# A two-layer graph kernel: one of 56 edge tiles fetched row by row from other queues, and two tiles of each window split in two

## The chip, the cores and the metric

The kernel runs on one core of a Trainium2 chip. The metric is device time in microseconds (us): the median before is 4029.43 us over 3 runs (4026.69 to 4031.82). One execution was profiled; its trace spans 4034.2 us, and that execution took 4036.0 us. Engines are named as in the profile: PE (TensorE matmul), PEld (TensorE weight load), DVE (VectorE), ACT (ScalarE), POOL (GpSimd), SP (SyncE, which only issues DMAs). SPq and ACTq are the instructions of those engines' queues that issue DMAs.

## The reference

Two graph layers, then a residual and a normalization, all in float32, with 12,500 nodes and 200,000 edges sorted by destination:

```
h = (1+eps1)*x + segment_sum(x[src], dst);  h = relu(h@W1a + b1a);  h = relu(h@W1b + b1b)   # x: 12500 x 256, h: 12500 x 512
g = (1+eps2)*h + segment_sum(h[src], dst);  g = relu(g@W2a + b2a);  y = g@W2b + b2b          # y: 12500 x 256
out = layernorm(x + y)
```

## The kernel before

**Tiles.** The sorted edges are cut into windows of 14 tiles of 128 edges (TILES = 14). Four windows make a round (56 tiles); 28 rounds cover the edges (ROUNDS). Both layers run over all rounds: layer index 0 gathers rows of `x` (256 floats, 1 KB), index 1 rows of `hidden` (512 floats, 2 KB). Below they are the first and the second layer.

**Gathers (POOL, gather_window, line 369).** For each tile POOL issues one indirect DMA (line 381) that fetches 128 rows by the tile's source indices into a slot of `rows`, a ring of two windows. A slot is free once PE has summed the tile that was there two windows earlier; POOL waits for that by groups of three or four tiles (`groups_summed`), and for the last group also for `shared_used`, because the last tile of a window is used once more by the window after it.

**Sums (PE, sum_window, line 462).** DVE turns the destination indices of a window into 15 one-hot matrices (build_onehot, lines 695 and 699). PE multiplies each one-hot matrix with its tile of rows and adds up in one bank of `sum_ps`: first the last tile of the window before (line 469, the shared tile), then the 14 tiles (line 475), each when its rows have landed. A float32 product of 128x128 with 128x256 or 128x512 appears in the trace as two PE instructions. DVE then forms `z` = scaled own rows + sum (line 747).

**Dense products.** Two windows (a half round, 256 nodes) are taken together. First layer: PE transposes z (line 488), ACT copies it to `zT` (line 577), PE sums the next window, then computes both dense products (line 499) with ACT's relu between them and after them (line 587), sums one more window, and computes the last product (line 522, W2a applied ahead of the second aggregation, so the second layer aggregates h@W2a); ACT copies the two results to `staged` (line 595) and SP stores them to `hidden`. Second layer: after its sum PE transposes, ACT applies relu (line 580), PE computes the last product, DVE and ACT normalize (lines 761 to 775, 600, 604), SP stores to `out`.

**SP (lines 232 to 365).** In program order, each round: source and destination indices of the windows (lines 235, 239; each waits until the window four back is summed), own rows (line 260), stores of finished windows (line 294, each waiting for the store before it), in the second layer residual rows. For own rows and stores a node number is read from SBUF into a register (value_load, lines 258 and 292) and checked. Engines run in program order; what an engine issues after a wait waits too.

## Time and profile before

| what | value |
|---|---|
| median of 3 runs | 4029.43 us (4026.69 to 4031.82) |
| profiled execution / its span | 4036.0 us / 4034.2 us |
| PE busy | 3739.7 us, 93% |
| POOL busy | 3000.1 us, 74% |
| DVE busy | 1032.5 us, 26% |
| ACT busy | 476.0 us, 12% |
| DMA: bytes read / written | 683.43 MB / 44.04 MB |
| TensorE clock granted | 0.991 of full (2.4 GHz) |

Busy time counts executing instructions only; issuing a DMA on SP or ACT isn't counted. A matmul's end is modelled, so PE's busy share is an upper figure. POOL's 3000 us are its 3136 gathers.

### The profile page before, as it was taken

The page shows a single profiled execution, that of the slowest core. Times are in us where ns is not written, and L with a number is a line of the kernel's source. Part 1 is how long each engine was busy: PE and PEld are TensorE (multiplying, and loading weights), DVE is VectorE, ACT ScalarE, POOL GpSimd, SP SyncE. Part 2 cuts the span into 40 slices and gives each one's busy share as a digit, 9 for nine tenths or more (in the row PEclk, how much of TensorE's full clock was granted, in tenths as well). Part 3 has the DMA queues.
Part 4 walks back from the last instruction along what each step waited for, and adds up shares of the span by engine and source line. Part 5 has one row for each costly group of instructions (what it writes and reads, how often), then busy time and mean ns, then how long its engine had stood idle before and what let it go on. Part 6 is the DMA issues. An engine that isn't in the chain of part 4 may idle for free.

```text
span 4034.2 us, 45896 instructions
## 1 busy us (share of the span) xinstructions
PE 3739.7 (93%) x12100; PEld 2161.5 (54%) x12100; DVE 1032.5 (26%) x4357; ACT 476.0 (12%) x1010; POOL 3000.1 (74%) x3145
## 2 busy tenths in 40 slices
PE   5999999999999999999989999999999999999998
PEld 4666666666666666666634444444444444444443
DVE  3221222222122222212113223332322333232232
ACT  0111111111111111111100000000000000000001
POOL 6777777777777777777567777777777777777775
PEclk9999999999999999999999999999999999999999
DMA  5444444444444444444377787877778787877876
GB/s 155 123 124 130 126 130 126 130 123 124 130 126 132 126 130 123 124 130 126 99 217 236 234 246 232 247 233 241 237 236 243 233 248 232 242 237 235 243 233 176
DMA packets 350353, 727.96 MB, mean 180 GB/s; under 512 B 125970, under 2 KB 169602, under 8 KB 350332
## 3 DMA queue, kind: packets, MB, share of 16 engines
q0 software_dynamic: 200704, 616.76, 52.5%
q1 hardware_dynamic: 145898, 107.82, 8.6%
q10 hardware_dynamic: 3730, 3.15, 0.2%
q8 instruction: 7, 0.11, 0.0%
q14 instruction: 14, 0.11, 0.0%
HBM read 683.43 MB, written 44.04 MB: 180 GB/s over the span
## 4 chain that ended last, share of the span: by engine, by line
POOL 57%; issue 18%; PE 18%; DMA 4%; POOLq 1%; ACT 1%; DVE 0%; SPq 0%; ACTq 0%; DVEq 0%
POOL rows L381 57%; PE a_ps L499 9%; PE sum_ps L475 7%; DMA rows<-in_x,src_idx 3%; PE b_ps L522 1%; POOLq L374 1%; DMA rows<-hidden,src_idx 1%; PE sum_ps L469 0%; ACT aT L587 0%; DMA before_cut<-in_dst 0%; POOLq L378 0%; DMA dst_idx<-in_dst_tiles 0%; SPq L250 0%; PE b_ps L520 0%; POOLq L376 0%
## 5 line engine op out<-in xcount | busy, mean ns | idle before, releaser
L475 PE MATMUL sum_ps<-rows,onehot 128*128 128x256 f32 (+1 forms) x6272 | 2252.9, 500 | 198.6 <-DMA rows<-in_x,src_idx 117.8
L381 POOL DMA_INDIRECT rows<-hidden,src_idx x1568 | 1498.1, 955 | 514.8 <-issue 473.1
L381 POOL DMA_INDIRECT rows<-in_x,src_idx x1568 | 1500.7, 957 | 486.8 <-issue 449.4
L475 PEld LDWEIGHTS sum_ps<-rows,onehot 128*128 128x128 f32 x6272 | 1131.0, 190 | 1281.3 <-DMA rows<-hidden,src_idx 495.4
L747 DVE SCALAR_TENSOR_TENSOR z<-own,own_scale,sum_ps 128x256 f32<-128x256 f32 (+1 forms) x224 | 137.4, 614 | 2706.8 <-PE sum_ps L475 2518.1
L699 DVE TENSOR_SCALAR onehot<-iota,dst_rel 128x128 f32<-128x128 f32 x3375 | 697.5, 298 | 8.0
L499 PE MATMUL a_ps<-aT,w1b_s 128*128 128x256 f32 x1792 | 401.7, 382 | 31.6 <-ACT aT L587 31.6
L522 PE MATMUL b_ps<-w2a_s,hT 128*128 128x512 f32 x896 | 393.8, 592 | 0.6 <-ACT hT L587 0.6
L499 PEld LDWEIGHTS a_ps<-aT,w1b_s 128*128 128x128 f32 x1792 | 335.9, 190 | 97.5 <-ACT aT L587 54.1
L522 PEld LDWEIGHTS b_ps<-w2a_s,hT 128*128 128x128 f32 x896 | 170.2, 190 | 191.3 <-issue 187.5
L522 PE MATMUL b_ps<-w2b_s,hT 128*128 128x256 f32 x896 | 225.0, 394 | 0.0
L499 PE MATMUL a_ps<-zT,w1a_s 128*128 128x256 f32 x896 | 217.9, 399 | 0.7 <-ACT zT L577 0.7
L499 PEld LDWEIGHTS a_ps<-zT,w1a_s 128*128 128x128 f32 x896 | 176.9, 203 | 34.9 <-ACT zT L577 1.0
L522 PEld LDWEIGHTS b_ps<-w2b_s,hT 128*128 128x128 f32 x896 | 162.1, 191 | 55.2 <-issue 37.5
L587 ACT ACTIVATE aT<-a_ps,b1a_s 128x256 f32<-128x256 f32 x224 | 106.3, 474 | 644.5 <-PE a_ps L499 644.5
L469 PE MATMUL sum_ps<-rows,onehot 128*128 128x256 f32 (+1 forms) x444 | 180.0, 487 | 0.0
L580 ACT ACTIVATE hT<-t_ps,b2a_s 128x256 f32<-128x256 f32 x224 | 94.2, 471 | 618.5 <-PE t_ps L488 618.5
L600 ACT ACTIVATE std<-var_eps 128x2 f32<-128x2 f32 x56 | 11.4, 203 | 1196.0 <-DVE var_eps L770 1196.0
L595 ACT ACTIVATE staged<-b_ps 128x512 f32<-128x512 f32 x112 | 66.9, 597 | 685.2 <-PE b_ps L522 685.2
L587 ACT ACTIVATE hT<-a_ps,b1b_s 128x256 f32<-128x256 f32 x224 | 106.2, 474 | 327.1 <-PE a_ps L499 327.1
L488 PEld LDWEIGHTS t_ps<-ident,z 128*128 128x128 f32 x672 | 78.6, 141 | 103.8 <-issue 58.0
L488 PE MATMUL t_ps<-ident,z 128*128 128x128 f32 x672 | 112.6, 283 | 22.8 <-ACT hT L580 22.2
(58 smaller groups left out, 498.4 us busy)
## 6 DMA issues: line engine op xcount, KB each, us to landing
hidden<-staged SPq DMA_DIRECT2D x112, 256.0 KB, 2.6
own<-hidden SPq DMA_DIRECT2D x112, 256.0 KB
rows<-in_x,src_idx POOLq DMA_INDIRECT x1568, 2.8
rows<-hidden,src_idx POOLq DMA_INDIRECT x1568, 3.8
own<-in_x SPq DMA_DIRECT2D x112, 128.0 KB
resid<-in_x SPq DMA_DIRECT2D x112, 128.0 KB, 3.6
out<-staged SPq DMA_DIRECT2D x112, 128.0 KB, 3.4
dst_idx<-in_dst_tiles SPq DMA_DIRECT2D x225, 7.5 KB
```

The lines of the kernel that those rows point to most:

```text
L374: pool.wait_ge(groups_summed, w * NG + g + 1)
L381: pool.indirect_dma_start(out=rows[:, slot, 0:F_TAB[layer]], out_offset=None, in_=table[layer][0:N_NODES, :], in_offset=bass.IndirectOffse ...
L469: nc.tensor.matmul(into, onehot[:, j % 2, 0, :], rows[:, slot, 0:F], start=True, stop=False).then_inc(shared_used, 1)
L475: mm = nc.tensor.matmul(into, onehot[:, j % 2, 1 + t, :], rows[:, slot, 0:F], start=(t == 0 and not shared), stop=(t == TILES - 1))
L488: mm = nc.tensor.transpose(into[:, j * P:(j + 1) * P], z[:, j0 + j, k * P:(k + 1) * P], ident[:, :])
L499: mm = nc.tensor.matmul(a_ps[:, m % 2, 0:NODES_H], w[:, k, m * P:(m + 1) * P], inT[:, k, :], start=(k == 0), stop=(k == blocks - 1))
L522: mm = nc.tensor.matmul(into, hT[:, k, j * P:(j + 1) * P], w_last[layer][:, k, :], start=(k == 0 and layer == 0), stop=(k == MB - 1))
L580: nc.scalar.activation(hT[:, k, :], t_ps[:, k % 2, 0:NODES_H], ACT.Relu, bias=b2a_s[:, k:k + 1]).then_inc(t_read, 1)
L587: nc.scalar.activation(to[:, m, :], a_ps[:, m % 2, 0:NODES_H], ACT.Relu, bias=bias[:, m:m + 1]).then_inc(a_read, 1)
L595: nc.scalar.activation(staged[:, j0 + j, :], b_ps[:, j, :], ACT.Copy).then_inc(b_read, 1)
L699: nc.vector.tensor_scalar(onehot[:, slot, t, :], iota[:, :], dst_rel[:, slot, t:t + 1], None, ALU.is_equal).then_inc(onehot_built, 1)
L747: nc.vector.scalar_tensor_tensor(out=z[:, j, 0:F], in0=own[:, j, 0:F], scalar=own_scale[:, layer:layer + 1], in1=sum_ps[:, j % 2, 0:F], op ...
```

## The change

In every round but the first of each layer, tile 11 of window 3 is no longer gathered by POOL. Its 128 source indices are loaded into one row (`fetch_idx`), DVE multiplies them by the bytes of a row (`fetch_at`), and SP and ACT load these addresses into registers and issue one DMA for each row into a tile `fetched` (fetch_rows): SP 80 of them in four chunks of 20, spread over its program, ACT 48 in three chunks of 16, two of them in the first half of a round and one in the second. SP reads the node numbers of several windows in one call, without the separate check; each window slot has a `stored` semaphore of its own; SP's stores of windows 2 and 3 move into the same round.

Tiles 12 and 13 of each window are gathered first. ACT copies them twice, rounding to F32R: once to SBUF (`high`), once to a PSUM bank; DVE subtracts that from the rows (`low`). PE multiplies these two tiles, and the shared tile, as two F32R products each (high and low) in place of one float32 product, at the end of the window. POOL's first group waits for `low_done`; the wait for `shared_used` moves from POOL to ACT. The one-hot matrices are stored as F32R, and read as float32 where the rows are float32.

```diff
-GROUPS = [[(0, 4), (4, 8), (8, 11), (11, TILES)], [(0, 3), (3, 6), (6, 10), (10, TILES)]]
+SPLIT_0 = TILES - 2
+GROUPS = [[(SPLIT_0, TILES), (0, 4), (4, 8), (8, SPLIT_0)]] * 2
+SPLIT = [1, 1]
+PIECE = 512
+PIECE_T = [PIECE // 256, PIECE // 512]
+PIECES = [[(GROUPS[n][g][1] - GROUPS[n][g][0]) // PIECE_T[n] for g in range(SPLIT[n])] for n in range(2)]
+PER_WIN = [sum(p) for p in PIECES]
...
+FETCH_J, FETCH_T = WINS - 1, TILES - 3
+FETCH_SLOT = (FETCH_J % 2) * TILES + FETCH_T
+ROWS_SEM = 16
+SP_CHUNKS = (20, 20, 20, 20)
+ACT_CHUNKS = (16, 16, 16)
+SP_ROWS = sum(SP_CHUNKS)
...
-        onehot = sb("onehot", [P, 2, 1 + TILES, P])
+        onehot = sb("onehot", [P, 2, 1 + TILES, P], F32R)
+        fetched = sb("fetched", [P, F_HID])
+        fetch_idx = sb("fetch_idx", [1, P], I32)
+        fetch_at = sb("fetch_at", [1, P], I32)
+        high = sb("high", [P, 2, SPLIT_T * F_HID], F32R)
+        low = sb("low", [P, 2, SPLIT_T * F_HID], F32R)
...
+        def fetch_rows(eng, kind, p0, n, layer):
+            row = F_TAB[layer] * 4
+            flat = table[layer].bitcast(U8).rearrange("n f -> (n f)")
+            starts = load_regs(kind, fetch_at[0:1, p0:p0 + n], (N_NODES - 1) * row,
+                               "each row's DMA checks its own address in the table")
+            for p, at in enumerate(starts, start=p0):
+                eng.dma_start(fetched[p:p + 1, 0:F_TAB[layer]].bitcast(U8),
+                              flat[bass.ds(at, row)].rearrange("(o b) -> o b", o=1)
+                              ).then_inc(fetch_landed[p // ROWS_SEM], 16)
         block_ctx = ctx.enter_context(nc.Block())
...
+            def node_regs(v, n):
+                return load_regs(mybir.EngineType.SP, base_i[0:1, bass.ds(v, n)], N_NODES,
+                                 "the DMA that uses the node checks its address")
             def load_nodes(tile, F, tab, v, windows, layer, loaded):
-                for j in windows:
-                    node = sp.value_load(base_i[0:1, bass.ds(v + j - layer * N_WIN, 1)],
-                                         min_val=0, max_val=N_NODES)
+                for j, node in zip(windows, node_regs(v + windows[0] - layer * N_WIN, len(windows))):
                     sp.dma_start(tile[:, j % WINS, 0:F], tab[bass.ds(node, P), :]).then_inc(loaded, 16)
...
+                    sp.wait_ge(stored[(j - 1) % WINS], stores(q + 1 if j else q))
...
+            def load_fetch_idx(r, layer):
+                at = ((r * WINS + FETCH_J - layer * N_WIN) * TILES + FETCH_T) * P
+                sp.dma_start(fetch_idx[:, :], src[bass.ds(at, P)].rearrange("(a b) -> a b", a=1)).then_inc(fetch_idx_in, 16)
...
-                def round_steps(r, first):
-                    round_loads(r, layer, False, (0, 1))
-                    if not first:
-                        store_windows(r - 2, (2, 3), layer)
+                load_fetch_idx(r0 + 1, layer)
+                round_loads(r0 + 1, layer, False, (0, 1))
+                def fetch_chunk(n):
+                    fetch_rows(sp, mybir.EngineType.SP, sum(SP_CHUNKS[:n]), SP_CHUNKS[n], layer)
+                def round_steps(r, last=False):
                     round_loads(r, layer, False, (2, 3))
+                    sp.wait_ge(fetch_at_ready, r - layer)
+                    sp.nop(nofuse=True)
+                    fetch_chunk(0)
                     sp.wait_ge(z_done, r * WINS)
                     sp.nop(nofuse=True)
                     own_load(r, layer)
-                    store_windows(r - 1, (0, 1), layer)
+                    store_windows(r - 1, (0,), layer)
+                    fetch_chunk(1)
+                    store_windows(r - 1, (1,), layer)
                     if layer:
                         sp.wait_ge(z_done, r * WINS + 1)
                         sp.nop(nofuse=True)
                         load_nodes(resid, F_OUT, x, (r - 1) * WINS, range(2, 2 + WINS), layer, resid_loaded)
-                round_steps(r0 + 1, True)
-                with sp.Fori(r0 + 2, r0 + ROUNDS) as r:
-                    round_steps(r, False)
+                    if not last:
+                        load_fetch_idx(r + 1, layer)
+                        round_loads(r + 1, layer, False, (0, 1))
+                    fetch_chunk(2)
+                    store_windows(r - 1, (2,), layer)
+                    fetch_chunk(3)
+                    store_windows(r - 1, (3,), layer)
+                with sp.Fori(r0 + 1, r0 + ROUNDS - 1) as r:
+                    round_steps(r)
+                round_steps(r0 + ROUNDS - 1, last=True)
...
-            def gather_window(layer, w, j, r):
...
-                    pool.wait_ge(groups_summed, w * NG + g + 1)
-                    if g == NG - 1:
-                        pool.nop(nofuse=True)
-                        pool.wait_ge(shared_used, w + 1 - layer)
+                    if g < SPLIT[layer]:
+                        pool.wait_ge(low_done, pieces_before(w, layer) - 2 * PER_WIN[layer] + pieces_to(layer, g)
+                                     + LOW_CREDIT)
+                    else:
+                        pool.wait_ge(groups_summed, w * NG + g - SPLIT[layer] + 1)
                     pool.nop(nofuse=True)
                     for t in range(t0, t1):
                         slot = (j % 2) * TILES + t
+                        if fetched_tile and j == FETCH_J and t == FETCH_T:
+                            continue
                         pool.indirect_dma_start(out=rows[:, slot, 0:F_TAB[layer]], out_offset=None, in_=table[layer][0:N_NODES, :],
                                                 in_offset=bass.IndirectOffsetOnAxis(ap=src_idx[:, j, t:t + 1], axis=0)
                                                 ).then_inc(rows_landed[slot], 16)
...
-                        slot = ((j + 1) % 2) * TILES + TILES - 1
-                        nc.tensor.matmul(into, onehot[:, j % 2, 0, :], rows[:, slot, 0:F],
-                                         start=True, stop=False).then_inc(shared_used, 1)
-                    for t0, t1 in GROUPS[layer]:
+                        for n, tile in enumerate((high, low)):
+                            mm = nc.tensor.matmul(into, onehot[:, j % 2, 0, :], part(tile, layer, j + 1, TILES - 1, TILES),
+                                                  start=(n == 0), stop=False)
+                        mm.then_inc(shared_used, 1)
+                    n_split = SPLIT[layer]
+                    groups = GROUPS[layer]
+                    for t0, t1 in groups[n_split:]:
                         for t in range(t0, t1):
                             slot = (j % 2) * TILES + t
-                            pe.wait_ge(rows_landed[slot], 16 * (2 * r + j // 2 + 1))
-                            mm = nc.tensor.matmul(into, onehot[:, j % 2, 1 + t, :], rows[:, slot, 0:F],
-                                                  start=(t == 0 and not shared), stop=(t == TILES - 1))
+                            if fetched_tile and j == FETCH_J and t == FETCH_T:
+                                for landed in fetch_landed:
+                                    pe.wait_ge(landed, 16 * ROWS_SEM * (r - layer))
+                                mm = nc.tensor.matmul(into, onehot[:, j % 2, 1 + t, :].bitcast(F32), fetched[:, 0:F],
+                                                      start=False, stop=False)
+                                continue
+                            pe.wait_ge(rows_landed[slot], 16 * gathers_to(j, t, r, layer, not fetched_tile))
+                            mm = nc.tensor.matmul(into, onehot[:, j % 2, 1 + t, :].bitcast(F32), rows[:, slot, 0:F],
+                                                  start=(t == groups[n_split][0] and not shared), stop=False)
+                        mm.then_inc(groups_summed, 1)
+                    for g in range(n_split):
+                        pe.wait_ge(low_done, pieces_before(w, layer) + pieces_to(layer, g) + LOW_CREDIT)
+                        for t in range(*groups[g]):
+                            for n, tile in enumerate((high, low)):
+                                last = n == 1 and g == n_split - 1 and t == groups[g][1] - 1
+                                mm = nc.tensor.matmul(into, onehot[:, j % 2, 1 + t, :],
+                                                      part(tile, layer, j, t, t + 1), start=False, stop=last)
                         mm.then_inc(groups_summed, 1)
...
+                def split_high(w, j, r):
+                    act.wait_ge(groups_summed, groups_after(w) - 2 * NG)
+                    act.wait_ge(shared_used, w + 1 - layer)
+                    slot = (j % 2) * TILES
+                    form = "p (t f) -> p t f"
+                    for n, (t0, t1) in enumerate(piece_tiles(layer)):
+                        for t in range(t0, t1):
+                            act.wait_ge(rows_landed[slot + t], 16 * (2 * r + j // 2 + 1))
+                        here = rows[:, slot + t0:slot + t1, 0:F_TAB[layer]]
+                        nc.scalar.activation(part(high, layer, j, t0, t1).rearrange(form, t=t1 - t0), here, ACT.Copy
+                                             ).then_inc(high_done, 1)
+                        act.wait_ge(low_done, pieces_before(w, layer) + n + 1 - HIGH_BANKS[layer] + LOW_CREDIT)
+                        nc.scalar.activation(high_bank(layer, n).bitcast(F32R).rearrange(form, t=t1 - t0), here, ACT.Copy
+                                             ).then_inc(high_done, 1)
...
+                def fetch_chunk(n):
+                    fetch_rows(act, mybir.EngineType.Activation, SP_ROWS + sum(ACT_CHUNKS[:n]), ACT_CHUNKS[n], layer)
                 with act.Fori(r0 + 1, r0 + ROUNDS) as r:
                     for h, j0 in ((2 * r - 1, 2), (2 * r, 0)):
                         j = 2 - j0
                         if layer == 0:
                             copy_transposes(h)
+                            split_high(r * WINS + j, j, r)
+                        else:
+                            split_high(r * WINS + j, j, r)
+                            copy_transposes(h)
+                        if j0:
+                            act.wait_ge(fetch_at_ready, r - layer)
+                            act.nop(nofuse=True)
+                            fetch_chunk(0)
+                        else:
+                            fetch_chunk(2)
+                        if layer == 0:
                             relu_products(h)
-                            copy_products(h, j0)
+                            split_high(r * WINS + j + 1, j + 1, r)
+                            copy_products(h, j0, r - 1 if j0 else r)
                         else:
-                            copy_transposes(h)
+                            split_high(r * WINS + j + 1, j + 1, r)
                             normalize(h, j0)
+                        if j0:
+                            fetch_chunk(1)
                 h = 2 * (r0 + ROUNDS) - 1
...
+                def split_low(w, j):
+                    slot = (j % 2) * TILES
+                    form = "p (t f) -> p t f"
+                    for n, (t0, t1) in enumerate(piece_tiles(layer)):
+                        dve.wait_ge(high_done, (pieces_before(w, layer) + n + 1) * 2)
+                        nc.vector.tensor_tensor(
+                            part(low, layer, j, t0, t1).rearrange(form, t=t1 - t0),
+                            rows[:, slot + t0:slot + t1, 0:F],
+                            high_bank(layer, n).rearrange(form, t=t1 - t0),
+                            ALU.subtract).then_inc(low_done, 1)
...
                     w = r * WINS + j
+                    split_low(w, j)
...
                 with dve.Fori(r0 + 1, r0 + ROUNDS) as r:
+                    dve.wait_ge(fetch_idx_in, 16 * (r - layer))
+                    nc.vector.tensor_scalar(fetch_at[:, :], fetch_idx[:, :], float(F * 4), None, ALU.mult
+                                            ).then_inc(fetch_at_ready, 1)
                     sums(r, 0)
                     sums(r, 1)
                     if layer:
```

## Rows read from the trace of the kernel before

**Rows 1.** The page, parts 1 and 4: busy time, and the chain that ended last.
```profile
PE 3739.7 (93%) x12100; PEld 2161.5 (54%) x12100; DVE 1032.5 (26%) x4357; ACT 476.0 (12%) x1010; POOL 3000.1 (74%) x3145
...
POOL 57%; issue 18%; PE 18%; DMA 4%; POOLq 1%; ACT 1%; DVE 0%; SPq 0%; ACTq 0%; DVEq 0%
```

**Rows 2.** The waits of POOL: in total us, times, longest us.
```profile
POOL rows L381 <- issue: 922.5, 3026, 0.3
...
POOL rows L381 <- PE sum_ps L475: 39.2, 106, 7.2
```

**Rows 3.** Stretches, gathers of line 381 alone: stretch, length, busy (count), clock, DMA share, GB/s.
```profile
200.00:1900.00 1700.00, 1289.08 (x1349) 0.99 0.44 127
...
2100.00:3900.00 1800.00, 1364.65 (x1429) 1.00 0.80 239
```

**Rows 4.** Stretches, all engines: PE, PEld, DVE, ACT, POOL; then clock, DMA share, GB/s.
```profile
200.00:1900.00 1700.00, 1568.61 (x6164) 1136.10 (x6162) 363.87 (x1632) 262.89 (x528) 1289.08 (x1349) 0.99 0.44 127
...
2100.00:3900.00 1800.00, 1732.25 (x4489) 761.93 (x4488) 542.21 (x2193) 151.80 (x357) 1364.65 (x1429) 1.00 0.80 239
```

**Rows 5.** The timeline of one half round, first layer: start, us, instruction.
```profile
799.51 0.59 ACT L577 ACTIVATE zT<-t_ps 128x512 f32<-128x512 f32 x1
...
811.76 0.47 ACT L587 ACTIVATE aT<-a_ps,b1a_s 128x256 f32<-128x256 f32 x1 [11.66 <-PE a_ps L499]
...
835.43 0.60 ACT L595 ACTIVATE staged<-b_ps 128x512 f32<-128x512 f32 x1 [2.84 <-PE b_ps L522]
...
835.92 0.59 ACT L577 ACTIVATE zT<-t_ps 128x512 f32<-128x512 f32 x1
...
822.32 6.21 PE L475 MATMUL sum_ps<-rows,onehot 128*128 128x256 f32 x28
...
828.36 7.03 PE L522 MATMUL b_ps<-w2a_s,hT 128*128 128x512 f32 x16
```

**Rows 6.** The timeline of SP, first layer: start, us, instruction.
```profile
862.90 0.33 SPq L235 DMA_DIRECT2D src_idx<-in_src_tiles  x1
...
863.32 0.38 SPq L239 DMA_DIRECT2D dst_idx<-in_dst_tiles  x1
...
864.80 3.79 SPq L260 DMA_DIRECT2D own<-in_x  x4
```

**Rows 7.** Lines that issue DMAs or load registers: count, ns min/median/max, first and last start.
```profile
L245 SPq DMA_DIRECT2D z<-in_dst x1: 288/288/288, 2.1 to 2.1; - x1
...
L249 SPq DMA_DIRECT2D cut_col_i<-in_dst x1: 313/313/313, 2.5 to 2.5; - x1
...
L559 ACTq DMA_DIRECT2D eps<-in_L_gnn_eps x2: 419/432/446, 0.8 to 1.3; - x2
...
L566 ACTq DMA_DIRECT2D b2a_s<-in_L_gnn_b2a x1: 539/539/539, 41.3 to 41.3; - x1
...
L258 SPq TENSOR_LOAD <-base_i x336: 262/268/323, 37.7 to 3991.8; - x168
```

**Rows 8.** Groups by shape: ACT copies from PSUM and SBUF.
```profile
L587 ACT ACTIVATE aT<-a_ps,b1a_s 128x256 f32<-128x256 f32 x224 | 106.3, 474 | 644.5 <-PE a_ps L499 644.5
...
L595 ACT ACTIVATE staged<-b_ps 128x512 f32<-128x512 f32 x112 | 66.9, 597 | 685.2 <-PE b_ps L522 685.2
...
L604 ACT ACTIVATE staged<-staged,shift,rstd 128x256 f32<-128x256 f32 x112 | 61.1, 593 | 24.0 <-DVE shift L775 24.0
```

**Rows 9.** The timeline at the start, POOL and ACT.
```profile
47.88 0.94 POOL L381 DMA_INDIRECT rows<-in_x,src_idx  x1 [7.15 <-PE sum_ps L475]
...
45.31 1.28 ACT L577 ACT_TABLE_LOAD   x1 [45.31 <-issue]
```

**Rows 10.** The timeline of DVE and POOL in the second layer.
```profile
2532.17 3.03 DVE L699 TENSOR_SCALAR onehot<-iota,dst_rel 128x128 f32<-128x128 f32 x15
...
2534.36 1.07 POOL L381 DMA_INDIRECT rows<-hidden,src_idx  x1 [0.30 <-issue]
...
2535.73 0.95 POOL L381 DMA_INDIRECT rows<-hidden,src_idx  x1 [0.31 <-issue]
```

More of the change, by code:

```diff
@@ L32 @@
 I32 = mybir.dt.int32
+U8 = mybir.dt.uint8
 ALU = mybir.AluOpType
@@ L191, in build @@
         shift_ready = sem("shift_ready")
-        stored = sem("stored")
+        stored = [sem(f"stored{j}") for j in range(WINS)]
         dve_step = sem("dve_step")
@@ L213, in build, with pieces_before, pieces_to, high_bank @@
         CREDIT = 2 * NG
+        LOW_CREDIT = 2 * max(PER_WIN)
+        def pieces_before(w, layer):
+            return w * PER_WIN[layer] + layer * N_WIN * (PER_WIN[0] - PER_WIN[1])
+        def pieces_to(layer, g):
+            return sum(PIECES[layer][:g + 1])
+        def high_bank(layer, n):
+            return t_ps[:, 1, :] if layer == 0 else a_ps[:, n % 2, :]
+        HIGH_BANKS = [1, 2]
+        def piece_tiles(layer):
+            for g in range(SPLIT[layer]):
+                t0, t1 = GROUPS[layer][g]
+                for t in range(t0, t1, PIECE_T[layer]):
+                    yield t, t + PIECE_T[layer]
+        def part(tile, layer, j, t0, t1):
+            F = F_TAB[layer]
+            return tile[:, j % 2, (t0 - SPLIT_0) * F:(t1 - SPLIT_0) * F]
         def groups_after(w):
@@ L399, in _ @@
                 if layer:
-                    pool.wait_ge(stored, 16 * N_WIN)
+                    for j in range(WINS):
+                        pool.wait_ge(stored[j], stores(ROUNDS))
                 with pool.If(general):
```

77 lines of the change are left out of this document (48 added, 29 removed).

## Prediction

> **What bounds the kernel now.** Read the page's busy shares first: PE 93%, POOL 74% [rows 1]. The share misleads. The chain that ended last runs through POOL for 57% and through "issue", the gap between two of POOL's gathers, for 18%. The view of waits confirms it: of POOL's idle time 922.5 us is that gap (3026 times, at most 0.3 us each), and only 39.2 us is waiting for PE to free a slot [rows 2]. So POOL issues gathers back to back, and PE follows. The pace comes from the stretches: 1700/1349 = 1.260 us a gather in the first layer, 1800/1429 = 1.260 in the second [rows 3]. A round of 56 costs 70.6 us, whatever PE does in it. How far PE is behind that bound: 1568.6 of 1700 us busy in the first layer, 1732 of 1800 in the second [rows 4]. ACT is nearly idle, 263 of 1700 us, but in the first layer PE and ACT hand each other work, and that chain is the thing to watch.
>
> **What is removed.** One gather in 27 rounds of each layer: 54 x 1.260 = 68 us, all on the path. A round then costs POOL 55 x 1.260 = 69.3 us, if nothing else takes over.
>
> **What one row's DMA costs its issuer (c).** No row of before shows a one-row DMA. SP's DMA with an address in a register follows the one before it by 863.32 - 862.90 = 0.42 us, of which 0.33 is the DMA instruction and 0.09 the register move and gaps [rows 6]. The nearest rows for few partitions are shorter, 0.29 and 0.31 us; ACT's own, 0.42 and 0.45, were issued while SP was issuing too; a DMA of many small pieces took 0.54 [rows 7]. I take 0.31 + 0.09. Addresses come to registers by a load of 0.27 us [rows 7]; one load a chunk is 0.02 a row, one a row 0.30. The code asks for a whole chunk in one call and leaves out the check, so I take 0.02: c = 0.42. The ends are 0.29 + 0.09 = 0.38 and 0.54 + 0.09 + 0.30 = 0.93. Today an own-rows DMA with its load and check costs (3.79 - 0.33)/3 = 1.15 us [rows 6].
>
> **ACT's 48 rows in the first layer.** This decides the result. Take a half round [rows 5]. From the start of zT's copy (799.51) to that of the first relu (811.76) ACT waits 11.7 us; from there to the next zT (835.92) is a fixed chain of 24.16 us: both products, one sum, the last product. In that idle stretch ACT now makes two split copies and one chunk. A split copy reads 512 floats from SBUF: 0.60 us for 512 from PSUM, plus 0.593 - 0.474 = 0.12 for SBUF [rows 8], so 0.72. The chunk starts when the second copy starts: 0.59 + 0.72 + 16c = 1.31 + 16c after zT. At c = 0.42 that is 8.0 us, inside the 12.25. But the first half's second chunk stands ahead of the next zT, starts with the last copy to `staged` (0.49 us before it), and pushes it back by 16c - 0.49; then the third chunk follows. With 0.5 us saved in the sum (below) the chain needs 2 x (1.31 + 24.16 - 0.5) - 0.49 + 48c = 49.45 + 48c us a round. At 0.42 that is 69.6 us, 0.3 above POOL's 69.3: ACT just takes over from POOL, and 1.0 of the 1.26 us is kept. Every 0.01 us of c costs 0.48 us a round, 13 us in all.
>
> **ACT in the second layer.** The chunk after normalization and the four split copies stand ahead of window 2's low part. Normalization took until about 8 us after a window's sum; 6.7 us of issue and 2.9 of copies more end about where PE finishes the next sum today, so little is late, and PE's 4% of idle time plus the F32R saving take it up.
>
> **SP.** 80c = 33.6 us a round beside its other work, some 20 DMAs at about 0.5, 10 us, in a round of 69: it fits. Its waits matter more. Chunk 0 stands ahead of the own rows: 20c = 8.4 us, plus about 2 of issue and 3.6 to land, in the 17.3 us until DVE forms the next z: cover 3 us, gone at c = 0.57. Chunks 2 and 3 wait until window 1 is summed, half a round: 40c plus 4 us for loads and stores, plus 3.6, is 24.4 of the 31 us until PE wants tile 11: cover 6, gone at c = 0.58. The stores of windows 2 and 3 stand behind these chunks, and ACT's copies that wait for them come half a round later: no cost.
>
> **F32R, ACT's and DVE's split.** In a window 3 of 15 products become pairs. A float32 tile of the first layer takes (828.36 - 822.32)/14 = 0.43 us [rows 5], in two PE instructions. No row shows F32R. If each F32R product costs as much as a float32 one, a window loses 1.3 us of PE time; if a pair costs as much as one of the two instructions, 0.22 us, it gains 0.6. I take 0.5, near the second, since the pair is two instructions as well. PE isn't the bound, so it counts only in the chain above. The bad end would cost 10 us a round in the second layer and leave PE as the bound. DVE's subtraction is under 1 us a piece on an engine busy 26%. Waiting for the low parts in place of `shared_used` costs POOL nothing while PE is less than a window behind.
>
> **The ends.** ACT's first split stands behind the weights' DMAs and a table load, 45.31 + 1.28; two copies and a subtraction later it is 48.8, and POOL, which went on at 47.88 [rows 9], is 1 us later. The tail behind the last gather stays.
>
> **The sum,** against the profiled span of 4034.2 us (its execution took 4036.0, 6.6 over the median of 4029.4): first layer 27 x (70.6 - 69.6) = 27 less, second 27 x (70.6 - 69.3) = 34 less, start 1 more: 60 less. From the median that gives **3970 us**.
>
> **The rivals.**
> *ACT's issue costs more than I take.* One place, ACT's three chunks in the first layer, and one price, c. It decides at 49.45 + 48c = 70.6 + 1.26, c = 0.467, where the first layer loses what the second gains. For it: ACT's own rows of 0.42 and 0.45, taken while SP was issuing; SP's chunks 2 and 3 fall on the same time as ACT's chunks 1 and 2. Against: the shorter rows for few partitions. At c = 0.50 a first-layer round is 73.4 us: 27 x 2.8 = 76 more, 34 less, 1 more: 4072. At 0.54 (ACT's row plus 0.11): 75.4, so 130 - 34 + 1 = 97 more: 4126. The Trainium skill speaks for it: the page "Perfetto Trace Analysis", section "DMA Instruction — HWDGE (DVE, Sync)", has a DMA's issue lock the descriptor generator, which the issuing engines share, and the profiled time includes the wait for that lock. By that rule the trace's longer rows under joint issue are lock waits, and the sum would be this rival's.
> *Gain and loss cancel,* c between 0.46 and 0.472: 4022 to 4038. Nothing but the rows on both sides of 0.467 speaks for it.
> *All one-row DMAs fall on one DMA engine.* In the second layer the engines are busy 0.80 at 239 GB/s [rows 3], so a 2 KB row takes 0.80 x 2048/(239e9/16) = 0.110 us of one of the sixteen. 128 rows are 14.1 us; that engine gives up 8 of a spread tile, 0.9. Its load becomes 0.80 x 70.6 + 13.2 = 69.7 us, over POOL's 69.3; the second layer keeps 0.9 of 1.26 us a round: 3980. The trace names no engine for a DMA. The Trainium skill does: "DMA: Bandwidth & Descriptors", section "Why a DMA increments its semaphore by 16 and not by 1", has a transfer with one row use one engine, the lowest-numbered. No run here shows it yet.
> *POOL's pace changes.* While DVE builds one-hot matrices a gather takes 1.07 us in place of 0.95 [rows 10]. If writing F32R ends that, 3082 gathers gain 0.007 us on the mean: 22 us where POOL is the bound, 11 if that is the second layer alone: down to 3948. That the gather's omission gives nothing would need POOL to wait for PE; 39 us of waits say no.
>
> **How the numbers follow.** Chances: the forecast's case (c up to 0.46) 0.42; one DMA engine 0.10; POOL faster 0.08; these three are faster, 0.60. Cancel 0.10. ACT's issue 0.27 and PE bound by F32R 0.03: slower, 0.30. About 0.2%, 8 us, is what a measurement can tell from no change. The range goes from 3947 (POOL faster in both layers) to 4110 (c = 0.53); above it, dearer issue, I leave 0.13, below it 0.05. The forecast's own range is 3962 to 4022: its low end is 68 us off, all of POOL's saving; its high end c = 0.46.
>
> **What would show it.** POOL's count of gathers in line 381 falls by 54, and its waits stay near 40 us; if they rise to 100 us or more, with PE waiting for ACT's relu or for the low parts in the first layer, the second rival's c is right. The DMA instructions of ACT's line in fetch_rows give c directly: start to start 0.42 or less, or more. Round lengths: 69.6 us in the first layer, 69.3 in the second. If PE waits for `fetched`, SP is late. I am wrong if the first layer's round is over 70.6 us, or if a gather's pace isn't 1.260.

## The result, and the profile after

The changed kernel takes 3966.89 us, the median of four runs (3962.3 to 3978.6), against 4029.4 before: a ratio of 0.9849, 95% interval 0.9826 to 0.9873: 1.5% less, clear of no change. The forecast was 3970. The profiled execution took 3963.8 us, its span 3962.1, and all that follows compares that span with the 4034.2 of before.

Parts 1 and 4 of the page, beside [rows 1]:

```profile
PE 3570.5 (90%) x12100; PEld 2191.0 (55%) x12100; DVE 1265.1 (32%) x4747; ACT 827.3 (21%) x1682; POOL 2939.0 (74%) x3091
...
PE 36%; POOL 29%; issue 13%; ACTq 9%; DMA 6%; ACT 3%; DVE 2%; POOLq 0%; SPq 0%; DVEq 0%
```

POOL has 54 instructions fewer, all of them gathers. The chain that ended last no longer runs through POOL for 57%: PE and ACT's queue (the one-row DMAs) hold parts of it. That chain follows one path back from the last instruction, so it alone doesn't say whether POOL stopped being the bound. The waits and the stretches say that it did not. POOL's waits, beside [rows 2]:

```profile
POOL rows L478 <- issue: 939.1, 2955, 38.6
POOL rows L478 <- PE sum_ps L583: 18.0, 59, 0.3
POOL rows L478 <- DVE low L940: 16.5, 27, 8.6
POOL rows L478 <- PE sum_ps L591: 9.1, 30, 0.3
POOL rows L478 <- PE sum_ps L579: 3.1, 10, 0.3
```

18.0 + 16.5 + 9.1 + 3.1 = 47 us of waiting, half of the 16.5 in one wait at the start. The others are at most 0.3 us each, no longer than the ordinary gap between two gathers. (The 38.6 in the first line is the change of layer.) Stretches, columns as in [rows 4]:

```profile
200.00:1870.00 1670.00, 1535.35 (x6181) 1132.62 (x6180) 432.31 (x1759) 361.92 (x724) 1265.02 (x1329) 0.96 0.45 130
2070.00:3830.00 1760.00, 1608.37 (x4464) 791.10 (x4462) 682.76 (x2419) 368.58 (x765) 1333.76 (x1399) 0.97 0.80 244
```

1670/1329 = 1.257 us a gather in the first layer, 1760/1399 = 1.258 in the second: 55 of them are 69.1 and 69.2 us. Measured from the end of window 3's `z` of one round to that of the next (the mean over the 27 rounds of a layer; so for all rounds below) a round fell from 70.65 to 69.27 us in the first layer and from 70.66 to 69.28 in the second. That is 27 x 1.38 x 2 = 74.5 us; the span fell by 72.1.

### The profile page after: what moved, and what is told of

The parts are those of the page before. It is cut to its first block, busy times and chain, and to the rows that moved or that the text cites. A ratio compares the mean times of both kernels' runs of the same rounds, so it can differ in the third digit from the quotient of the medians.

```text
span 3962.1 us, 61299 instructions
## 1 busy us (share of the span) xinstructions
PE 3570.5 (90%) x12100; PEld 2191.0 (55%) x12100; DVE 1265.1 (32%) x4747; ACT 827.3 (21%) x1682; POOL 2939.0 (74%) x3091
## 3 DMA queue, kind: packets, MB, share of 16 engines
q10 hardware_dynamic: 8914, 7.15, 0.6%
## 4 chain that ended last, share of the span: by engine, by line
PE 36%; POOL 29%; issue 13%; ACTq 9%; DMA 6%; ACT 3%; DVE 2%; POOLq 0%; SPq 0%; DVEq 0%
POOL rows L478 29%; PE sum_ps L583 14%; PE a_ps L615 10%; PE b_ps L638 9%; ACTq L304 7%; DMA rows<-hidden,src_idx 4%; DMA rows<-in_x,src_idx 2%; PE sum_ps L591 2%; ACTq L294 1%; PE b_ps L636 1%; DVE onehot L854 1%; ACT aT L719 1%; PE sum_ps L568 1%; ACT a_ps L701 0%; ACT t_ps L701 0%
## 5 line engine op out<-in xcount | busy, mean ns | idle before, releaser
L583 PE MATMUL sum_ps<-rows,onehot 128*128 128x256 f32 (+1 forms) x5268 | 1897.3, 508 | 214.1 <-DMA rows<-hidden,src_idx 114.4
L478 POOL DMA_INDIRECT rows<-hidden,src_idx x1541 | 1469.0, 953 | 508.0 <-issue 490.0
L478 POOL DMA_INDIRECT rows<-in_x,src_idx x1541 | 1468.6, 953 | 480.1 <-issue 449.0
L583 PEld LDWEIGHTS sum_ps<-rows,onehot 128*128 128x128 f32 x5268 | 984.9, 195 | 1027.7 <-issue 449.4
L854 DVE TENSOR_SCALAR onehot<-iota,dst_rel 128x128 fp32r<-128x128 f32 x3375 | 697.4, 299 | 8.0
L940 DVE TENSOR_TENSOR low<-rows,t_ps 128x512 fp32r<-128x512 f32 x112 | 77.0, 687 | 1309.6 <-ACT t_ps L701 1309.6
L940 DVE TENSOR_TENSOR low<-rows,a_ps 128x512 fp32r<-128x512 f32 x224 | 153.8, 687 | 545.0 <-ACT a_ps L701 544.7
L698 ACT ACTIVATE high<-rows 128x512 fp32r<-128x512 f32 x336 | 208.5, 621 | 556.2 <-issue 504.6
L615 PE MATMUL a_ps<-zT,w1a_s 128*128 128x256 f32 x896 | 246.0, 429 | 28.6 <-ACT aT L719 27.8
L591 PE MATMUL sum_ps<-high,onehot 128*128 128x256 f32 (+1 forms) x448 | 213.4, 485 | 39.9 <-DVE low L940 39.8
```

Source lines behind the costliest of these rows:

```text
L478: pool.indirect_dma_start(out=rows[:, slot, 0:F_TAB[layer]], out_offset=None, in_=table[layer][0:N_NODES, :], in_offset=bass.IndirectOffse ...
L583: mm = nc.tensor.matmul(into, onehot[:, j % 2, 1 + t, :].bitcast(F32), rows[:, slot, 0:F], start=(t == groups[n_split][0] and not shared), ...
L591: mm = nc.tensor.matmul(into, onehot[:, j % 2, 1 + t, :], part(tile, layer, j, t, t + 1), start=False, stop=last)
L615: mm = nc.tensor.matmul(a_ps[:, m % 2, 0:NODES_H], w[:, k, m * P:(m + 1) * P], inT[:, k, :], start=(k == 0), stop=(k == blocks - 1))
L698: nc.scalar.activation(part(high, layer, j, t0, t1).rearrange(form, t=t1 - t0), here, ACT.Copy).then_inc(high_done, 1)
L854: nc.vector.tensor_scalar(onehot[:, slot, t, :], iota[:, :], dst_rel[:, slot, t:t + 1], None, ALU.is_equal).then_inc(onehot_built, 1)
```

## The experiments

All times are device microseconds. The runs were taken on several chips, whose medians for the kernel before lie between 4022 and 4037 us, so the ratio to the kernel before on the same chip is what compares them. The us are medians, but the rounds are those of one profiled execution each. For "54 gathers, chunk moved" and "no split, chunk moved" that one took 16 us more than the median, 0.3 us a round; for "no split" it took 12 us less. Between executions of POOL-bound kernels the mean length of a gather alone goes from 951 to 957 ns, 0.3 us over 55 gathers. Differences of 0.3 us between rounds say nothing.

| kernel | us | ratio (95%) | round, layer 1 | round, layer 2 |
|---|---|---|---|---|
| before | 4029.4 | 1 | 70.65 | 70.66 |
| the change | 3966.9 | 0.9849 (0.9826 to 0.9873) | 69.27 | 69.28 |
| no fetch | 4037.3 | 0.9999 (0.9989 to 1.0008) | 70.69 | 70.60 |
| no split | 4033.6 | 0.9989 (0.9979 to 0.9999) | 71.79 | 69.10 |
| 54 gathers | 3944.7 | 0.9748 (0.9710 to 0.9786) | 69.78 | 68.17 |
| 54 gathers, chunk moved | 3890.6 | 0.9672 (0.9655 to 0.9688) | 68.16 | 68.25 |
| chunk moved | 3954.9 | 0.9835 (0.9818 to 0.9851) | 69.10 | 69.10 |
| no split, chunk moved | 3952.2 | 0.9823 (0.9807 to 0.9839) | 69.44 | 69.47 |
| ACT 22, 21, 21 | 4722.4 | none | 85.33 | 81.82 |
| ACT 22, 22, 20 | 4412.7 | 1.0977 (1.0957 to 1.0998) | 80.79 | 73.87 |
| ACT 24, 20, 20 | 4167.5 | 1.0338 (1.0307 to 1.0370) | 76.64 | 69.53 |
| SP 19, 21, 19, 21 | 3991.7 | 0.9885 (0.9868 to 0.9901) | 69.45 | 70.36 |
| own rows first | 3967.6 | 0.9827 (0.9810 to 0.9843) | 69.42 | 69.36 |
| four pieces | 3969.7 | 0.9833 (0.9816 to 0.9849) | 69.51 | 69.31 |

**Is it the gather alone? No fetch.**

```diff
-                        if fetched_tile and j == FETCH_J and t == FETCH_T:
-                            continue
...
-                    fetch_chunk(0)
```

> The changed kernel without the fetch: GpSimd gathers all 56 tiles of a round again, no one-row DMAs, no address load; the split of the last two tiles, the four-part stores and GpSimd's new waits stay. Theory (GpSimd's number of gathers sets both layers): 56 x 1.257 us plus 0.2 makes rounds of 70.6 us, the time about 4030 us, no gain over the kernel before. Rival (the gain comes from TensorE's shorter work and the earlier freed buffers of the split): rounds stay at 69.3 us and the time at 3967 to 3985 us with all 56 gathers.

No gain, and the old rounds to 0.1 us. The split, the shorter PE work and the new waits save nothing where POOL issues 56 gathers. The gain is the gather's.

**Does the gather need the split? No split.**

```diff
-                        for n, tile in enumerate((high, low)):
-                            mm = nc.tensor.matmul(into, onehot[:, j % 2, 0, :], part(...))
+                        nc.tensor.matmul(into, onehot[:, j % 2, 0, :], rows[:, slot, 0:F], ...)
...
-                            split_high(r * WINS + j, j, r)
...
-                    split_low(w, j)
```

> The changed kernel with the fetch but without the split: the last two tiles and the shared tile are again summed as fp32 from rows, groups and GpSimd's waits as in the kernel before. Theory (gather count): 55 gathers, rounds of 69.3 us, 3967 us within 8. Rival (the split is what lets TensorE follow): TensorE was busy 96% of the second layer's 70.66-us rounds, 68.0 us of each, and with nothing of that saved a 69.3-us round leaves it 1.3 us, so the second layer stays above 69.9 us a round and the time is 3985 to 4029 us.

4034 us on this chip; by the ratio 0.9989 x 4029.4 = 4025, inside the rival's range, but not in the rival's place: the second layer gained in full, 69.10 us, with PE busy 1674.6 of 1760 us. The first layer lost most of what the second gained, 27 x 1.14 = 31 of 27 x 1.56 = 42 us. There PE waits for the relu, once ACT's chunk has made it late (PE's waits without the split):

```profile
PE a_ps L612 <- ACT aT L716: 157.2, 83, 4.9
```

After the change as it is, that wait is 59.4 us. So the split isn't there for PE's share; it shortens the ACT/PE chain of the first layer, in which PE's sums lie too. From the end of the last relu to the first copy to `staged` it takes 9.43 us without the split and 8.85 with it in each half round. That makes 1.2 us a round, not the 2.5 between 71.79 and 69.27. The larger part is PE's clock. Two rounds without the split, each cut at its chunk-free `zT` and 37 us later (columns as above):

```profile
814.10:851.10 37.00, 36.44 (x155) 28.67 (x154) 7.56 (x34) 5.58 (x12) 28.17 (x30) 1.00 0.50 143
851.10:884.24 33.14, 27.20 (x104) 19.56 (x104) 7.90 (x35) 5.36 (x11) 24.07 (x27) 0.95 0.39 112
...
884.24:921.24 37.00, 36.44 (x155) 28.67 (x154) 7.50 (x34) 5.58 (x12) 28.16 (x30) 1.00 0.49 144
921.24:957.07 35.83, 29.89 (x104) 21.48 (x104) 7.71 (x35) 5.35 (x11) 24.00 (x27) 0.86 0.36 102
```

About the same work behind ACT's chunks takes 27.2 or 29.9 us, as the clock is at 0.95 or 0.86 there. In all 27 rounds the dense products behind the third chunk run in part at the lower clock: from the start of the first relu to the end of the last they take 12.1 to 14.9 us, 13.7 on the mean, against 10.8 in the other half round. Without these 2.9 us a round would be about 68.9 us, just under POOL's pace. With the split the mean is 11.2.

**What is just under POOL? 54 gathers.**

```diff
-                        if fetched_tile and j == FETCH_J and t == FETCH_T:
+                        if fetched_tile and slot == FETCH_SLOT:
                             continue
```

> The changed kernel with one more gather a round left out: the tile with the same buffer as the fetched one in window 1 isn't gathered after each layer's first round, and TensorE reads the buffer's old rows, so its sums are not the reference's; all other work is unchanged. GpSimd alone: 54 x 1.257 + 0.2 = 68.1 us a round in both layers, 68 us less, 3899 us. Theory with the chain (49.45 + 48 x 0.41 = 69.1 us in the first layer just under GpSimd's 69.3): the first layer gains only 0.2 us a round, 5 us in all, and the second 34, so about 3928 us. Rival (TensorE or the own rows bound the second layer already): 3960 us.

3945 us, between the theory and the rival; by the ratio 0.9748 x 4029.4 = 3928, the theory's own figure, but with a wide interval (one of the four executions took 3917 us) and not for the theory's reason. The second layer followed POOL to 68.17. The first got slower than with 55 gathers, and POOL now waits there for the low parts:

```profile
POOL rows L478 <- DVE low L940: 45.2, 48, 7.9
```

Its rounds come mostly in two lengths, 67.7 (13 of 27) and 72.1 us (10). The stretches of one of each (columns as above; a round begins at ACT's first chunk):

```profile
975.08:982.08 7.00, 3.92 (x12) 2.73 (x12) 4.43 (x18) 1.37 (x4) 5.31 (x6) 0.76 0.43 127
982.08:1005.84 23.76, 22.88 (x95) 16.94 (x96) 4.86 (x19) 6.00 (x13) 17.97 (x20) 1.00 0.40 111
...
1042.84:1049.84 7.00, 3.49 (x12) 2.42 (x12) 4.25 (x18) 1.41 (x4) 5.18 (x6) 0.74 0.39 115
1049.84:1077.99 28.15, 27.25 (x95) 19.87 (x96) 4.55 (x19) 6.02 (x13) 18.43 (x20) 0.82 0.34 98
```

In both rounds PE is busy about half of the 7 us in which ACT issues, and the granted clock falls toward its lower level, 1.2 GHz of 2.4. In the first it is back at 1.00 in the next stretch. In the second it stays low for part of it (0.82), and about the same 95 products take 27.25 us in place of 22.88: that is the round's 4.4 us. So the floor of the chain is 67.7 us, with 4.4 us more in the rounds in which the clock, fallen while PE waited, comes back late. With both, the chain's mean in this run is 69.78 us, above POOL's 69.3.

**Taking the chunk out of the chain.** ACT's second chunk stood between the last copy to `staged` and the next `zT`. The timeline of ACT in the changed kernel (start, us, instruction, in brackets the idle time before it and what ended it):

```profile
817.12 0.60 ACT L727 ACTIVATE staged<-b_ps 128x512 f32<-128x512 f32 x1 [7.84 <-PE b_ps L638]
820.55 0.60 ACT L727 ACTIVATE staged<-b_ps 128x512 f32<-128x512 f32 x1 [2.84 <-PE b_ps L638]
821.84 5.31 ACTq L304 DMA_DIRECT2D fetched<-in_x  x16
827.20 0.60 ACT L709 ACTIVATE zT<-t_ps 128x512 f32<-128x512 f32 x1 [6.05 <-issue]
...
859.55 0.60 ACT L701 ACTIVATE t_ps<-rows 128x512 fp32r<-128x512 f32 x1
860.25 5.42 ACTq L304 DMA_DIRECT2D fetched<-in_x  x16
```

A few us before the chunk ACT stands idle for 7.84 us. Moved there, it looks like this:

```profile
811.30 5.29 ACTq L304 DMA_DIRECT2D fetched<-in_x  x16
819.00 0.60 ACT L727 ACTIVATE staged<-b_ps 128x512 f32<-128x512 f32 x1 [7.84 <-PE b_ps L638]
822.43 0.60 ACT L727 ACTIVATE staged<-b_ps 128x512 f32<-128x512 f32 x1 [2.84 <-PE b_ps L638]
822.92 0.59 ACT L709 ACTIVATE zT<-t_ps 128x512 f32<-128x512 f32 x1
```

`staged` comes 7.84 us after ACT's last work as before, and `zT` starts 0.49 us behind the second copy, where it was 827.20 - 820.55 = 6.65: 6.2 us are out of the chain, and the chunk is free. Three kernels have this edit, in the first layer alone:

```diff
                             split_high(r * WINS + j + 1, j + 1, r)
+                            if j0:
+                                fetch_chunk(1)
                             copy_products(h, j0, r - 1 if j0 else r)
...
-                        if j0:
+                        if j0 and layer:
                             fetch_chunk(1)
```

With 54 gathers:

> The same gather left out as in the run with 54 gathers (one tile's sums use old rows), and ScalarE's second chunk of the first layer moved ahead of copy_products, into the 7.84 us in which ScalarE waits for TensorE's b_ps. Theory (in the run with 54 gathers the first layer hung on the ScalarE/TensorE chain: 67.7 us in its quick rounds, 72.1 in those in which TensorE's granted clock fell to its lower level after it had waited): the moved chunk takes 6.8 us out of the chain, GpSimd alone is left, 54 x 1.257 + 0.2 = 68.1 us in both layers, about 3901 us. Rival (the place of the chunk doesn't matter, the first layer's loss comes from the left-out gather's other effects): 3945 us as before the move.

Both layers fell to POOL's pace, 68.2 us. One place in ACT's program took 1.6 us a round out of the first layer: the chain had held it. With 55 and nothing left out:

> The changed kernel with only that second chunk moved ahead of copy_products in the first layer; 55 gathers, nothing left out. Theory (GpSimd's 55 x 1.257 + 0.2 = 69.3 us is the bound of both layers, with the chain just under it): rounds of the first layer become even, 68.5 to 70 us with none of 72 to 75, TensorE's clock stays at the higher level, and the time changes by 0 to 5 us, 3962 to 3967. Rival (the rounds of 72 to 75 us are time lost): 27 x 1.6 = 43 us less, 3924 us.

Rounds of 66.9 to 70.9 us, none of 72 to 75, mean 69.10. The rival's 43 us aren't there: POOL's count had set the mean all along, and the long rounds were made up for by quicker ones after them. The theory was wrong on the clock: it still falls in each round's wait for chunk 0 (0.54 to 0.76 over 7 us in four rounds read), but is back before the next products or early in them, which take 10.8 to 11.9 us. Without the split:

> The kernel without the split (rounds of 71.8 us in the first layer, 69.1 in the second) with the second chunk moved ahead of copy_products. Theory (without the split TensorE's longer fp32 sums lie in the same ScalarE/TensorE chain, and that chain alone holds the first layer): with 6.8 us out of the chain the first layer falls to GpSimd's 69.3 and the time to about 3965 us. Rival (the split is needed because it frees the gathers' buffers earlier): the first layer stays above 71 us a round, 4010 to 4034 us.

69.44 and 69.47 us. With the chunk in its free place the split of the last two tiles is worth nothing that these runs can tell: 0.9823 against 0.9835, each inside the other's interval. These two are the quickest full kernels, but their intervals overlap that of the change (0.9826 to 0.9873).

**The price of ACT's rows.** 64 rows on ACT, 64 on SP, cut three ways.

```diff
-SP_CHUNKS = (20, 20, 20, 20)
-ACT_CHUNKS = (16, 16, 16)
+SP_CHUNKS = (16, 16, 16, 16)
+ACT_CHUNKS = (22, 21, 21)
```

> 64 rows on ScalarE (22, 21 and 21) and 64 on SyncE (4 x 16) in place of 48 and 80. Theory (the first layer's ScalarE/TensorE chain is 49.45 + n x c us a round, c measured as 0.41 us a row in the changed kernel): 49.45 + 64 x 0.41 = 75.7 us against 69.3, so 27 x 6.4 = 173 us more, about 4140 us, all of it in the first layer. The same chain with the forecast's c of 0.42: 4156 us. Rival (ScalarE issues in places where it would wait anyway): 3967 to 3990 us.

Its four executions took 4630, 4711, 4734 and 4739 us; the rounds are those of the one of 4734. Even the quickest lost 663 us, nearly four times what was expected, and the second layer paid too. The DMAs were not dearer, 0.34 us from one to the next. ACT's register loads were. Line 294 in the changed kernel, then in this one (count; ns min/median/max):

```profile
L294 SPq TENSOR_LOAD <-fetch_at x216: 1204/1404/2152, 88.9 to 3911.2; - x108
...
L294 ACTq TENSOR_LOAD <-fetch_at x162: 1185/1197/1740, 95.6 to 3922.5; - x162
```

```profile
L294 SPq TENSOR_LOAD <-fetch_at x216: 977/1173/1742, 87.7 to 4670.4; - x108
...
L294 ACTq TENSOR_LOAD <-fetch_at x162: 1859/4677/5305, 94.4 to 4688.2; - x162
```

The loads of 21 registers took 4.7 to 5.3 us, that of 22 took 1.9 to 2.3. I first put it down to the odd number:

> 64 rows on ScalarE again, but in chunks of 22, 22 and 20 in place of 22, 21 and 21. In the run with 21 the register load of a chunk took 4.7 us, that of 22 took 1.9 and of 20 1.4. Theory (an odd number of registers is what is dear, not the rows): the three chunks take 9.4 + 9.4 + 8.2 = 27.1 us a round in place of 33.7; the first layer's chain is 67.7 + 6.7 = 74.4 us, up to 4.4 more where TensorE's clock falls, the second's 81.8 - 6.6 = 75.2 us; 3967 + 27 x (5.1 to 9.5) + 27 x 5.9 = 4264 to 4383 us. Rival (16 more rows cost what they cost, about 1 us each, however they are cut): 4700 us.

4413 us, beyond the upper end. One of the two loads of 22 took 1.9 to 2.3 us, the other 4.9 to 5.5, so the number isn't it. On SP:

> SyncE's four chunks are 19, 21, 19 and 21 rows in place of 20 each; 80 rows as before. Theory (any odd number of registers makes the register load take some 4.7 us in place of 1.4): SyncE works 4 x 3.3 = 13 us more a round; it waits 1058 us over the kernel for sums before it fetches indices, 19.6 us a round, so most of it is hidden, 3967 to 3990 us. Rival (only 21 is dear): loads of 19 take 1.4 us, SyncE has 6.6 us more, no change. Rival (SyncE's later rows reach TensorE too late): more than 4000 us, with TensorE waiting for the fetched tile.

19 registers took 1.6 to 2.2 us, 21 took 4.3 to 5.2: odd numbers fall as a cause. SP's extra 2 x 3.3 us a round were hidden in the first layer and cost 1.1 us a round in the second, a part of it seen as PE's wait for the low parts (216 us against 40); by which step it gets there wasn't singled out. What the dear loads share is where they start. Loads from words 0, 16, 20, 32, 40, 48, 60, 64, 80, 96, 108 and 112 of `fetch_at` were cheap; those from 19, 59, 86 and 107 were dear. So a last cut, 24, 20 and 20, starts at 64, 88 and 108:

> 64 rows on ScalarE in chunks of 24, 20 and 20, so that each chunk's register load starts at a word of fetch_at that is a multiple of four (64, 88, 108). In the runs so far loads of 16 to 22 words took 1.0 to 2.1 us from such a word (0, 16, 20, 40, 64, 80, 108 ...) and 4.4 to 5.4 us from others (19, 59, 86, 107), odd count or not. Theory (the start of the load decides): no load above 2.3 us; the three chunks take 10.0 + 8.3 + 8.3 = 26.6 us against 20.4 of 48 rows, the first layer's quick rounds are 67.7 + 6.2 = 73.9 us and those with TensorE's lower clock 78.2, the second layer's rounds 69.8, the time 3967 + 27 x (4.6 to 8.9) + 27 x 0.5 = 4105 to 4221 us. Rival (the number of rows or their share is what is dear): as with 22, 22 and 20, 4413 us.

```profile
L294 ACTq TENSOR_LOAD <-fetch_at x162: 1417/1436/2068, 96.6 to 4127.4; - x162
```

No load over 2.07 us, and 4167 us, in the middle of the range: 27 x (76.64 - 69.27) = 199 us of the loss lie in the first layer, 7 in the second. POOL waits for the chain:

```profile
POOL rows L478 <- DVE low L940: 209.8, 83, 8.1
```

The quick rounds were 75.3 us, 1.4 more than worked out. Quick round against quick round, 16 rows more on ACT cost 75.3 - 67.7 = 7.6 us, 0.48 a row, where c = 0.42 makes 6.7; the 0.9 isn't accounted for.

**SP's order.**

```diff
-                    fetch_chunk(0)
                     sp.wait_ge(z_done, r * WINS)
                     sp.nop(nofuse=True)
                     own_load(r, layer)
+                    sp.wait_ge(fetch_at_ready, r - layer)
+                    sp.nop(nofuse=True)
+                    fetch_chunk(0)
```

> The load of the own rows moved ahead of SyncE's first chunk and of its wait for the addresses. Theory (the second layer hangs on GpSimd's count, the 268 us that VectorE waits for own rows are covered by buffers): these waits go, rounds stay at 69.3 us, the time at 3960 to 3970 us. Rival (they delay z and through it TensorE): some 2 us a round of the second layer back, 3915 us.

The waits of VectorE for own rows went, and the time stayed: 3967.6 us against 3969.7 of the change's own instructions on the same chip (the next run). PE's granted clock in the second layer rose from 0.97 to 1.00 of full, and that gained nothing either. The long rounds of the first layer went too, but for its first one (73.9 us), although ACT's chunks stay where they were: the place of the chunk isn't all that brings them, and what else does wasn't looked into.

**Pieces:**

```diff
-                              flat[bass.ds(at, row)].rearrange("(o b) -> o b", o=1)
+                              flat[bass.ds(at, row)].rearrange("(o k b) -> o k b", o=1, k=4)
```

> Each one-row DMA written as four pieces of 256 bytes (first layer) or 512 bytes (second). Rival on record (each one-row DMA goes whole through one engine and holds up what lies behind it): the own rows' and GpSimd's transfers of the second layer land sooner, rounds fall by up to 0.2 us, 3955 to 3965 us. Theory (GpSimd's issue sets both layers): no change of the round, 3962 to 3972 us, as long as an issue takes ScalarE no longer than 0.34 us; each 0.02 us more is 1 us a round in the chain, and from 0.03 us more the first layer slows.

This doesn't test the rival: the trace shows the same instruction as in the changed kernel, one element of 1024 bytes (2048 in the second layer), since the pieces lie one behind the other. It is a second measurement of the change, 0.9833 against 0.9849.

## Why the prediction was right

**POOL's 54 gathers: right.** With the gather back (no fetch) both layers return to the old rounds. With one more left out and the chunk moved, the median falls by 3954.9 - 3890.6 = 64 us on one chip, 1.19 us a round, where a gather costs 1.26.

**ACT takes over in the first layer, at 69.6 us: not so.** This is the term that was mis-sized. POOL stayed the bound there too, and the layer kept the whole gather: 1.38 us a round, 37 us in all against the 27 worked out. The second layer kept 37 against 34. Part of both is the pace of this execution: 27 x 55 x 0.0036 = 5 us in the first layer, where a gather took 1.257 in place of 1.260, and 27 x 55 x 0.0016 = 2 in the second. The chain's floor is 67.7 us, 1.9 lower than my 49.45 + 48c. c was nearly right by two errors that cancel: from one DMA to the next 0.345 us where I took 0.40, and 1.20/16 = 0.075 a row for the register load where I took 0.02, together 0.42. But in two of the three chunks the load runs on ACT's queue beside the split copies, and the chain sees only 860.25 + 5.42 - 859.55 = 6.12 us for 16 rows, 0.38 a row. That makes 48 rows 32 x 0.38 + 16 x 0.42 = 18.9 in place of 20.2, 1.3 of the 1.9. The other 0.6: the second split copy starts 859.55 - 858.55 = 1.00 us after `zT`, not 1.31, in each half round, since a split copy took 0.62 in place of 0.72 and each of ACT's copies starts some 0.1 us before the one ahead of it ends. What the step left out altogether was the clock: five rounds of 72 to 75 us, harmless only because POOL was the bound on the mean. In the run with 54 gathers, with the clock's falls, the chain took 69.78 us, near the forecast's 69.6 but by another way.

**That 3970 came so near is luck in part.** The terms of the sum, read from the trace, give 72 us less (two layers of 37, the ends 2 more), not 60. The medians differ by 62.5, because the profiled execution before was 6.6 us above its median and the one after 3 below. The second measurement of the change (0.9833) is 67 us less. The 7 us by which the first layer's term was short, 27 x (1.26 - 1.0), lie well inside the ratio's interval, which is 19 us wide.

**The rival "ACT's issue costs more": right as a mechanism, not here.** With 64 rows the chain sets the first layer, as it says: 49.45 + 64 x 0.42 = 76.3 us, measured 75.3 in quick rounds and 76.64 on the mean. Its price was wrong: ACT's one-row DMA took 0.232 us and SP's 0.228. Of ACT's 2592 one-row DMAs 1140 started within 0.5 us of one of SP's; from such a one to ACT's next it took 0.357 us on the mean, from the others 0.336. In the run with 24, 20 and 20 it is the other way round, 0.331 beside SP's and 0.346 elsewhere. So no price of issuing together is shown; any is within 0.02 us a DMA here, not the 0.08 to 0.12 of the rival. The Trainium skill's lock on the descriptor generator ("Perfetto Trace Analysis", section "DMA Instruction — HWDGE (DVE, Sync)") names a wait of that kind; these runs don't show it.

**One DMA engine for all one-row DMAs: not seen.** It was to hold the second layer at 69.7 us; the change has 69.28, and the chunk moved 69.10. Either the rows don't share one engine or it has more room than the estimate gave it; no run shows which. The gathers of the second layer do take longer to land (a median of 4.5 us, 3.8 before), which costs no round.

**"POOL's pace changes": not by F32R.** The pace differs between executions. These are the first layer's gathers (count; busy us, mean ns of one) in the run with four pieces, which has the change's instructions, and in that without the split, whose one-hot matrices are float32:

```profile
L478 POOL DMA_INDIRECT rows<-in_x,src_idx x1541 | 1474.3, 957 | 480.5 <-issue 450.9
...
L477 POOL DMA_INDIRECT rows<-in_x,src_idx x1541 | 1467.7, 952 | 533.5 <-issue 431.1
```

Before it was 957 too, and in the change 953.

**SP: the cover was wrong, the cost right.** I gave the own rows 3 us of cover. In the second layer VectorE waits 268 us for them:

```profile
DVE z L902 <- DMA own<-hidden: 267.8, 24, 11.9
...
SPq L427 <- DVE fetch_at L963: 187.8, 27, 7.1
```

I had left out that chunk 0 itself waits for `fetch_at`, which VectorE computes only after the normalization. The waits cost nothing, as the run with the own rows first shows; that the tiles buffered ahead take them up is the likely reason, not shown by itself. The fetched tile was never late; PE has no wait for it in the change.

**F32R: near.** In the chain, where it was to save 0.5 us a half round, it saved 9.43 - 8.85 = 0.58 (from the last relu to `staged`, above). PE's busy time shows less in the first layer. Where POOL sets the round, without the split and with it (the chunk moved in both), PE was busy 64.5 and 63.6 us a first-layer round, 66.2 and 63.2 a second-layer one: 0.2 and 0.75 us a window, against 0.5. That it counts only in the chain was right, and there it decided, mostly through the clock: without it the change, as it stands, would have gained next to nothing (0.9989).

**The ends: right.** POOL's wait at the start grew from 7.15 to 8.56 us (1 forecast); the tail behind the last `z` took 1.0 us more, and the change of layer 0.8.

## What to carry to other kernels

Work that is moved to an idle engine costs by its place in that engine's program, not by the engine's busy share: the same 16 DMAs cost 6.2 us a round in front of `zT` and nothing a few lines earlier, in front of a wait. A helper edit that looks necessary (the split) may only be paying for a bad place of another one, so try the place first. When a bound moves by 2%, work out the next one too: here its floor stood 1.6 us below, its mean with the clock's falls not below at all (69.8 us), and 16 more rows on ACT turned a gain of 1.5% into a loss of 3%.

## What the hardware showed that was not expected

- A load of registers from `fetch_at` depends on the word where it starts. From words that are multiples of four, loads of 16 to 24 registers took 1.0 to 2.3 us; from words 19, 59, 86 and 107, loads of 21 and 22 took 4.3 to 5.5 us. Both queues show it, and so do both layers. Small loads from another tile show it too: SP's four node numbers of the own rows, from a multiple of four, took 0.30 to 0.49 us in the change; the four of the residual rows, from a word two past one, 0.90 to 1.29. Why is not shown.
- A one-row DMA's instruction took 0.23 us at the median whether it moves 1 KB or 2 KB, on SP and ACT alike; from one to the next it was 0.33 us on SP and 0.345 on ACT, on the mean.
- TensorE's granted clock fell to its lower level in nearly every first-layer round, after a wait of a few us for ACT. Whether it came back before the next products made 4.4 us of difference in a round of 67.7, and without the split it was late in every round.
